# Attention scores from four key copies, each over 32 rows of the array, with the units' halves sharing all four banks

## What was changed

The masked key copies are four per batch in place of eight, and a score matmul contracts over 32 rows (four heads) with 256 columns out, in place of 64 rows and 512 columns; there are sixteen score matmuls a unit in place of eight. Each quarter of the heads has a bank of its own, and even and odd units take the lower and the upper half of each of the four banks. The masks, four matmuls a unit in place of two, wait for the maximum of the unit before as well as for the shift of the unit before that; the shift of a unit waits for the scores of the next unit. VectorE does the maximum of unit k+1 directly behind the shift of unit k in every step, and the residual addition ahead of `swap_halves`. ScalarE makes two key copies ahead of the exponentials in each step.

```diff
-        k_own = sb("k_own", [P, 2, HALF, SEG + SEQ])
+        k_own = sb("k_own", [P, 2, QUARTER, SEG + SEQ])
...
             def masks(u):
                 c = u % 2
+                if u >= 1:
+                    pe.wait_ge(max_ready, u)
                 if u >= 2:
                     pe.wait_ge(shifted, u - 1)
-                for half in range(2):
-                    by_head = S[:, 2 * c + half].rearrange("p (h k) -> p h k", k=WIN)
+                for quarter in range(4):
+                    by_head = S[:, quarter, QUARTER * WIN * c:QUARTER * WIN * (c + 1)].rearrange("p (h k) -> p h k", k=WIN)
                     lo = SEG if c else 0
-                    pe.matmul(by_head[:, :, lo:WIN], ident_b, mask[:, c, lo:WIN].unsqueeze(1).to_broadcast([P, HALF, WIN - lo]),
+                    pe.matmul(by_head[:, :, lo:WIN], ident_b, mask[:, c, lo:WIN].unsqueeze(1).to_broadcast([P, QUARTER, WIN - lo]),
                               start=True, stop=False, skip_group_check=True)
...
-                    for half in range(2):
-                        rows = slice(64 * half, 64 * half + 64)
-                        mm = pe.matmul(S[SEG * q4:SEG * q4 + SEG, 2 * c + half], qT[rows, b % 2, SEG * s:SEG * s + SEG],
+                    for quarter in range(4):
+                        rows = slice(32 * quarter, 32 * quarter + 32)
+                        mm = pe.matmul(S[SEG * q4:SEG * q4 + SEG, quarter, QUARTER * WIN * c:QUARTER * WIN * (c + 1)],
+                                       qT[rows, b % 2, SEG * s:SEG * s + SEG],
                                        k_own[rows, b % 2, :, SEG * s:SEG * s + WIN], start=False, stop=True, skip_group_check=True)
...
             def shift(u):
                 dve.wait_ge(max_ready, u + 1)
+                dve.wait_ge(scores_made, min(u + 2, UNITS))
...
                 shift(k)
+                if k + 1 < UNITS:
+                    maximum(k + 1)
                 if g2 is not None:
                     scale_score(g2)
                 if g0 is not None:
                     sum_places(g0)
+                if k >= 1:
+                    add_residual(k - 1)
                 if k % 2 == 0 and (k + 4) // 2 < BATCHES:
                     swap_halves((k + 4) // 2)
-                if k % 2 and k + 1 < UNITS:
-                    maximum(k + 1)
-                if k >= 1:
-                    add_residual(k - 1)
...
-                if k % 2 == 0:
-                    maximum(k + 1)
...
-            spread_k(0, 0, HALF)
+            spread_k(0, 0, QUARTER)
             copy_v(0)
-            spread_k(1, 0, HALF)
+            spread_k(1, 0, QUARTER)
...
                 if k % 2 and (k + 3) // 2 < BATCHES:
-                    spread_k((k + 3) // 2, 0, 3)
+                    spread_k((k + 3) // 2, 0, 2)
+                elif k >= 2 and k % 2 == 0 and (k + 2) // 2 < BATCHES:
+                    spread_k((k + 2) // 2, 2, QUARTER)
...
                 exponentials(k, 0)
                 exponentials(k, 1)
...
-                if k % 2 and (k + 3) // 2 < BATCHES:
-                    spread_k((k + 3) // 2, 3, HALF)
```

More of the change, by code:

```diff
@@ L21 @@
 PAIRS = HEADS // 2
+QUARTER = HEADS // 4
 VALS = HD + 1
@@ L62, in _layout @@
     return at
-NF = _layout(CF, [("cos", SEQ), ("sin", SEQ), ("ident", P), ("centre", P), ("own8", HALF), ("tok", ROWS),
+NF = _layout(CF, [("cos", SEQ), ("sin", SEQ), ("ident", P), ("centre", P), ("own4", QUARTER), ("tok", ROWS),
                   ("rev", 8), ("first", 8), ("part", 1), ("half", 1), ("upto", 64), ("before", 64), ("tile", TILES)])
@@ L88, in constants @@
     put(f, CF, "sin", (np.sin(angle)[:, d] * np.where(d < HD // 2, 1.0, -1.0)[None, :]).T)
-    put(f, CF, "own8", (p[:, None] // HD % HALF == np.arange(HALF)[None]))
+    put(f, CF, "own4", (p[:, None] // HD % QUARTER == np.arange(QUARTER)[None]))
     put(f, CF, "tok", p[:, None] + P * np.arange(ROWS)[None])
@@ L568, in swap_halves, with quarters, by_quarter @@
                 dve.stream_shuffle(flat, flat, [i ^ (HD // 2) for i in range(32)]).then_inc(turned_half, 1)
-            def both(u):
-                return S[:, 2 * (u % 2):2 * (u % 2) + 2].rearrange("p a (h k) -> p (a h) k", k=WIN)
+            def quarters(u):
+                return S[:, :, QUARTER * WIN * (u % 2):QUARTER * WIN * (u % 2 + 1)].rearrange("p a (h k) -> p a h k", k=WIN)
+            def by_quarter(a):
+                return a.rearrange("p (a h) -> p a h", a=4)
             def maximum(u):
                 dve.wait_ge(scores_made, u + 1)
-                dve.tensor_reduce(neg_max[:, u % 2], both(u), AX.X, ALU.max, negate=True).then_inc(max_ready, 1)
+                dve.tensor_reduce(by_quarter(neg_max[:, u % 2]), quarters(u), AX.X, ALU.max, negate=True).then_inc(max_ready, 1)
             def shift(u):
                 dve.wait_ge(max_ready, u + 1)
+                dve.wait_ge(scores_made, min(u + 2, UNITS))
                 if u >= 2:
                     dve.wait_ge(scores_turned, 2 * (u - 1))
-                dve.tensor_tensor(below_max[:, u % 2], both(u), neg_max[:, u % 2].unsqueeze(2).to_broadcast([P, HEADS, WIN]),
-                                  ALU.add).then_inc(shifted, 1)
+                dve.tensor_tensor(below_max[:, u % 2].rearrange("p (a h) k -> p a h k", a=4), quarters(u),
+                                  by_quarter(neg_max[:, u % 2]).unsqueeze(3).to_broadcast([P, 4, QUARTER, WIN]), ALU.add).then_inc(shifted, 1)
             def summed():
@@ L950, in spread_k @@
                 for h in range(lo, hi):
-                    ins = act.activation(k_own[:, b % 2, h, SEG:], k_pad[:, b % 2, SEG:], ACT.Identity, scale=cfs("own8")[:, h:h + 1])
-                if hi == HALF:
+                    ins = act.activation(k_own[:, b % 2, h, SEG:], k_pad[:, b % 2, SEG:], ACT.Identity, scale=cfs("own4")[:, h:h + 1])
+                if hi == QUARTER:
                     ins.then_inc(k_own_ready, 1)
```

## The computation

```python
b, n, dim = x.shape          # 32, 256, 128
h, d, s = 16, 8, 8           # heads, head width, segments
m = n // s                   # 32
q = rotate(split_heads(x @ Wq, h)) * d ** (-0.5)
kv = rotate(split_heads(x @ Wkv, h))
qs, kvs = q.reshape(-1, s, m, d), kv.reshape(-1, s, m, d)
kvs_ccs = concatenate([kvs[:, :-1], kvs[:, 1:]], axis=2)       # 64 keys a segment
lsim = einsum('csmd,csnd->csmn', qs[:, 1:], kvs_ccs)           # causal mask on the last 32
attn1 = softmax(lsim, axis=-1)                                 # segment 0 likewise, over 32 keys
out1 = einsum('csij,csjd->csid', attn1, kvs_ccs)
out = concatenate([merge(out0) @ Wo0 + bo0, merge(out1) @ Wo + bo], axis=1)
x = layernorm(x + out)
x = layernorm(x + expert_of_each_token(x))                     # 8 experts, 128 -> 512 -> 128, gelu
```

## The kernel as it stood

| | before |
|---|---|
| median of 3 runs | 486.62 us (484.63 to 488.03) |
| profiled execution, its own time | 489.53 us |
| its span | 487.3 us |
| mean granted clock of TensorE | 0.974 of full speed |
| TensorE matmul busy (PE) | 445.3 us, 91% |
| VectorE busy (DVE) | 407.0 us, 84% |
| ScalarE busy (ACT) | 284.3 us, 58% |
| GpSimd busy (POOL) | 336.6 us, 69% |
| chain that ended last, share by engine | PE 63%, ACT 14%, DMA 6%, DVE 6%, issue 5% |

### Profiler output for the unedited kernel

How to read it: one execution, slowest core, us unless ns; L and a number is a source line. 1 busy time by engine, 2 the same in 40 slices (tenths; PEclk the granted TensorE clock), 3 DMA queues, 4 the chain that set the end, 5 groups by cost and what they waited for, 6 DMA issues and landing times.

```text
span 487.3 us, 21953 instructions
## 1 busy us (share of the span) xinstructions
PE 445.3 (91%) x7770; PEld 331.1 (68%) x7771; DVE 407.0 (84%) x1426; ACT 284.3 (58%) x823; POOL 336.6 (69%) x460
## 2 busy tenths in 40 slices
PE   3799999999999999999999999669999999999990
PEld 2356565666656566566565656449999999999980
DVE  5489999999999999999999999764778867777771
ACT  3556766666676676676667667226555655655640
POOL 2434577787877878877887877445777877677773
PEclk9989999999999999999999999788999999999996
DMA  7623333433343334334334333247888988888810
GB/s 200 179 69 71 85 87 87 97 97 90 79 113 82 89 91 101 89 91 106 81 81 106 95 85 81 65 118 198 259 213 255 259 266 236 237 226 238 237 41 0
DMA packets 85470, 64.36 MB, mean 132 GB/s; under 512 B 41506, under 2 KB 73060, under 8 KB 85376
## 3 DMA queue, kind: packets, MB, share of 16 engines
q1 hardware_dynamic: 68736, 28.45, 24.8%
q10 hardware_dynamic: 12288, 26.05, 19.5%
q0 software_dynamic: 4352, 8.60, 4.9%
HBM read 49.18 MB, written 14.34 MB: 130 GB/s over the span
## 4 chain that ended last, share of the span: by engine, by line
PE 63%; ACT 14%; DMA 6%; DVE 6%; issue 5%; SPq 3%; POOL 1%; POOLq 0%; ACTq 0%; DVEq 0%
PE T L485 13%; PE S L475 12%; ACT k_own L951 10%; PE T L400 9%; PE S L390 6%; PE M L358 5%; PE M L414 5%; ACT prob_t L942 3%; PE M L448 3%; PE M L449 3%; PE S L378 2%; PE M L445 2%; DMA k_rows<-v_rows 2%; DMA k_rows<-v_own 2%; PE M L422 2%
## 5 line engine op out<-in xcount | busy, mean ns | idle before, releaser
L976 ACT ACTIVATE hidT<-S,w_tile 128x128 f32<-128x128 f32 x284 | 81.2, 368 | 57.9 <-PE S L475 55.7
L951 ACT ACTIVATE k_own<-k_pad,cf_sb 128x256 f32<-128x256 f32 x256 | 108.7, 503 | 2.4 <-POOL k_pad L1063 2.3
L942 ACT ACTIVATE prob_t<-T 128x512 f32<-128x512 f32 x128 | 69.7, 595 | 52.3 <-PE T L400 52.2
L1123 POOL DMA_INDIRECT out<-done_rows,token_i x71 | 71.5, 1007 | 19.8 <-issue 16.9
L575 DVE TENSOR_REDUCE neg_max<-S 128x16 f32<-128x1024 f32 x64 | 77.6, 1213 | 2.7 <-PE S L390 2.7
L1076 POOL TENSOR_TENSOR rstd<-veps,cf_sb 128x1 f32<-128x1 f32 x64 | 36.3, 567 | 61.4 <-DVE veps L615 61.0
L1090 POOL DMA_INDIRECT routed_rows<-row,place_i x64 | 68.9, 1076 | 14.1 <-issue 10.9
L485 PE MATMUL T<-w_sb,hidT 128*128 x568 | 76.4, 277 | 1.9 <-issue 1.0
L581 DVE TENSOR_TENSOR below_max<-S,neg_max 128x1024 f32<-128x1024 f32 x64 | 77.7, 1214 | 0.1
L475 PE MATMUL S<-rowsT,w_tile 128*128 128x128 f32 x568 | 77.0, 279 | 0.0
L390 PE MATMUL S<-k_own,qT 64*32 64x512 f32 x1024 | 71.4, 615 | 0.0
(11 more groups left out here) (120 smaller groups left out, 707.2 us busy)
## 6 DMA issues: line engine op xcount, KB each, us to landing
w_tile<-w_with_b ACTq DMA_DIRECT2D x71, 322.0 KB, 4.0
v_own<-k_rows SPq DMA_DIRECT2D x128, 72.0 KB, 2.4
rows_in<-routed_rows SPq DMA_DIRECT2D x71, 66.0 KB
k_rows<-v_rows SPq DMA_DIRECT2D x32, 144.0 KB, 2.8
xT<-x_turned SPq DMA_DIRECT2D x32, 128.0 KB, 3.1
x_in<-in_x SPq DMA_DIRECT2D x32, 128.0 KB, 3.6
out<-done_rows,token_i POOLq DMA_INDIRECT x71, 3.8
routed_rows<-row,place_i POOLq DMA_INDIRECT x64, 2.7
```

What stands on the lines that cost most here:

```text
L942: act.activation(prob_t[:, u % 2, 4 * half:4 * half + 4].rearrange("p n q -> p (n q)"), T[:, half], ACT.Exp, scale=SCALE).then_inc(prob_re ...
L951: ins = act.activation(k_own[:, b % 2, h, SEG:], k_pad[:, b % 2, SEG:], ACT.Identity, scale=cfs("own8")[:, h:h + 1])
L976: ins = act.activation(hidT[:, j % 2, c * P:(c + 1) * P], S[:, j % 2, c * P:(c + 1) * P], ACT.Gelu, bias=w1_tile[:, j % W1_RING, FF + c:FF ...
L1123: nc.gpsimd.indirect_dma_start(out=out_rows, out_offset=bass.IndirectOffsetOnAxis(ap=token_i[:, j:j + 1], axis=0), in_=done_rows[:, j], in ...
```

## On the chip

New time over old: 1.0498, so slower.

| | before | after |
|---|---|---|
| median, runs of the comparison | 486.65 us (484.63 to 488.03, 4 runs) | 510.03 us (508.69 to 511.62, 4 runs) |
| ratio after to before | | 1.0498 (95% interval 1.0461 to 1.0534) |
| span of the profiled execution | 487.3 us | 508.4 us |

The account below looks back on a forecast made before the run. The prediction took VectorE's order as the tighter limit of the attention stage, with TensorE also full. The stage nets about zero and the start saves 2.0 us: 486.6 - 2.0 = 484.6 us, range 476 to 495.

Parts of the forecast that it names:

- VectorE bounds the stage, and the change takes no work from it: Attention stage: VectorE, busy 48.72 of 50 us, is the tighter limit; maximum and shift stay about 1.21 us each.
- Scores at about 0.7 us: Attention stage: a unit's score matmuls fall from 1.09 us to an estimated 0.7, giving TensorE 0.4 us a unit.
- the prediction's own terms, 0.55 and 0.2: Scores of a unit: 0.55 us for sixteen tiles with half the columns, 0.2 for 16 more weight loads.
- The rival case: Scores stay at 1.09 us, shifts start 0.4 us later, half unhidden: about 497 us; slower by over 1% had chance 0.27.
- The shift 0.72 us behind the values: Attention stage: waiting for the next unit's scores, the shift begins 0.72 us after the values, not 0.59.
- the 0.08 that was put for the signal: Attention stage: about 0.08 us assumed for the signal from the end of the scores to the shift's start.
- I expect the earlier turn to give most of that back, so the stage nets about zero: Attention stage: TensorE turning attention rows earlier offsets most of the later shift's 8 us over 62 units.
- one moved wait: Attention stage: the shift's wait for the next unit's scores, 0.13 us later, or 8 us over 62 units without other slack.
- 2.0 us saved at the start by fewer key copies: At the start, first scores wait for the first batch's copies; four fewer at 0.503 us save 2.0 us once.

Follow-up runs that it names:

- a kernel whose additions drifted: The kernel before, with swap_halves moved from ahead of the residual addition to directly behind the maximum in steps k%4==0 alone: 499.16 us against 487.13, ratio 1.0292.

## Review

### Why the prediction was wrong

A step is counted here from the start of one shift to the start of the next, and steps go in fours, k%4==0 to k%4==3, as the experts are chosen once for four units.

The main cause of the 23.4 us is the order of VectorE's operations: the kernel before with nothing but the new order took 500.26 us against 485.26, 15.0 us more (13 to 20 by the interval of the ratio). In its trace are 11.9 of the 17.4 us by which forty steps of the stage grew. Moving the maximum up pushed two cheap operations behind it, and each is the first link of a chain.

- swap_halves, a shuffle of 0.74 us, releases GpSimd's additions of the keys and queries. They now meet at_top and keyed, two VectorE operations of the choice of experts, each with two SBUF operands. These last 0.47 and 0.65 us in place of 0.19 and end right behind the additions. The stretch, 0.28 + 0.46 = 0.74 us, is the growth of the steps k%4==2, 4.74 to 5.50 us, with the order alone as in the changed kernel. In a kernel whose additions drifted, steps k%4==2 without the overlap took 4.70 to 4.80 us and those with it 5.12 to 5.93. The page "SBUF — State Buffer" of the Trainium skill, section "SBUF: two separate sides", says that VectorE and GpSimd share a pair of ports as an exclusive lock, taken by a VectorE operation with two SBUF inputs against a GpSimd operation that reads SBUF, and that the loser blocks for the whole instruction. The trace agrees: at_top ended 0.05 us behind the addition `k_pad`, while `stats` and `top`, with one SBUF operand each, kept their 0.28 and 0.16 us beside the same addition.
- sum_places, a sum of 0.18 us, releases a small conversion (`place_i`) on ScalarE, which stands ahead of the exponentials. They began 2.58 us behind the shift in place of 2.16, and with the new order alone the steps k%4==0 grew from 4.32 to 4.73 us. In a changed kernel whose choice of experts stood ahead of swap_halves, sum_places put back ahead of the maximum moved the exponentials from 2.58 to 1.96 us and these steps from 5.16 to 4.95 us.

The second cause is the waits that the shared banks need, in the stage and at the start. By the medians the changed kernel has 0.31 us more a group of four steps than the one with the order alone (20.30 against 19.99), with its few long steps 0.55 us, and its first shift comes at 20.77 us against 18.68 there (20.24 with the shift's wait alone, 18.42 before). Why the waits are there, no run tests; the page "PSUM — Partial Sum Buffer" of the Trainium skill, section "PSUM bank collisions raise a hardware error", says that TensorE writing and VectorE reading one bank in the same 32 partitions at the same time is an error whatever the columns.

How firmly the loss divides so: alone in the kernel before, with scores of 1.09 us, the shift's wait cost 14.7 us (499.95 against 485.26), as much as the order. The two costs, each alone, add to more than the whole (29.7 against 23.4 us), so they overlap. By kind of step: in steps k%4==2 the order alone gives the whole growth of 0.76 us and the wait alone nothing; in steps k%4==0 the two give 0.41 and 0.42 us alone, and the changed kernel has 0.73; in steps k%4==3 they give nothing and 0.48 us, and it has 0.21. No run has the changed kernel with the old order, so what it would win back is open. With the choice of experts put ahead of swap_halves it took 512.79 us, no less than its 510.03, and with sum_places moved back as well 505.5: in both, GpSimd came late, waited some 28 of 150 us for its own rows, and another VectorE operation with two SBUF operands was stretched, from 0.18 to up to 0.77 us.

Point by point:

- VectorE bounds the stage, and the change takes no work from it: right in the second half, it has 1426 instructions before and after, with maximum and shift at 1214 and 1222 ns. The first half rests on its idle time of 1.28 us in 50. The chain that ended last, before the change, gave VectorE 6%, TensorE 63% and ScalarE 14%, so more than one path was near the limit.
- Scores at about 0.7 us: right, 0.74 (the prediction's own terms, 0.55 and 0.2, give 0.75). The rival case, that sixteen tiles run no better than eight, is not what happened.
- The shift 0.72 us behind the values: the mechanism was right and the term too small. It measured 0.89 in three kinds of step, since from the modelled end of the scores to the shift it is 0.22 us; no run shows the 0.08 that was put for the signal. In steps k%4==3 VectorE came later still, at 1.81.
- "I expect the earlier turn to give most of that back, so the stage nets about zero": this is the step that failed. From the first to the last shift the stage took 20.0 us more. A gain appeared in steps k%4==1 alone (4.94 to 4.72 by the medians, and none by the mean). And the sum priced one moved wait, but none of the operations that changed places in VectorE's order; these made the greater part of the loss.
- 2.0 us saved at the start by fewer key copies: wrong in sign. The four copies ended at 11.3 us, but in both kernels the first scores start at the end of the masks, 13.20 us now against 13.04, and not at the end of the copies. Then the masks of unit 1 waited 1.47 us for the first maximum, and the projection behind them took 0.95 us longer. The first shift came 2.35 us later.

TensorE's and ScalarE's freed time was real (48.50 to 44.13 and 33.43 to 23.19 us of 50) and bought nothing: what set the length of the steps was now VectorE's order and the waits.

### What to carry to other kernels

In a fixed order on a full engine, a big operation moved up is a delay for everything it passes. For each operation that it passes, ask which engine it releases, and what will run beside what afterwards; here a shuffle of 0.74 us and a sum of 0.18 us mattered more than a third off the scores.

Busy share hides contention: an operation that is held up counts as busy. Compare the mean ns of the small operations and the number of instructions in equal stretches, and compute the period by kind of step, as a median and as a total: the kind that grew points to the cause, and the total shows the rare long steps that a median hides.

Sharing a buffer to speed one engine turns two free orders into a strict alternation. Price the wait by the whole distance from the producer's last work to the consumer's start, the signal with it.

### What the runs showed that was not expected

- A VectorE operation on 128 x 32 numbers, 0.19 us alone, took up to 0.80 us beside a GpSimd addition of 128 x 256. When the operations of the choice of experts were moved away from the additions of the keys, another such operation, 0.18 us alone, took up to 0.77 us beside a third addition and ended 0.06 us behind it.
- The same 32 score matmuls took 0.74 us in the changed kernel and 0.89 to 1.29 us in half of the units of the kernel with the choice of experts and sum_places moved, at a granted clock of 1.00. The cause was not looked for.
- GpSimd's scatter of a row is a loop of its own: in three kernels whose swap_halves came late, GpSimd waited 24 to 28 us, of 150, for a row sent one step earlier. In a fourth, with swap_halves late in steps k%4==2 alone, it waited 2.3 us, and in the kernel before that wait does not show.
